# Three pairs of probability buffers instead of two, with GpSimd taking half of the remainders

## The diff under test

The three probability buffers hold three pairs (six tiles) each; `p_full` and `p_lo` share one place, so that a remainder is written over its full value. GpSimd makes the remainder of every pair's second tile, after VectorE has made that of the first. A pair's matmuls with the values stand at the end of an odd slot, five slots behind, instead of at the start of an even slot, four behind. `copy_u` stands ahead of the exponential, two slots later than before, and the transfers, reciprocals and additions that follow it are moved with it. The waits that protect the buffers are changed accordingly.

```diff
--- before.py
+++ after.py
@@ -123,9 +123,11 @@
 
     TILE = T * 4
     p_place, pf_place, halves_place, attnT_place = take(8 * TILE), take(4 * TILE), take(4 * TILE), take(8 * TILE)
-    p_hi = at("p_hi", [P, 4, T], p_place)
-    p_lo = at("p_lo", [P, 4, T], p_place + 4 * TILE)
-    p_full = at("p_full", [P, 4, T], pf_place)
+    PAIRS = 3
+    assert pf_place == p_place + 8 * TILE
+    p_hi = at("p_hi", [P, 2 * PAIRS, T], p_place)
+    p_full = at("p_full", [P, 2 * PAIRS, T], p_place + 2 * PAIRS * TILE)
+    p_lo = at("p_lo", [P, 2 * PAIRS, T], p_place + 2 * PAIRS * TILE)
     u_place = take(2 * TILE)
     u_sb = at("u_sb", [VW, 2, T], u_place)
     rows = at("rows", [P, 2, T], u_place)
@@ -253,7 +255,7 @@
                        + [(32, "recip", 0, 0), (46, "recip", 0, 1), (62, "recip", 0, 2), (14, "recip", -1, 3)])
 
         ATTN_AT = [{37: (0, 0), 51: (0, 1)}, {3: (-1, 2), 18: (-1, 3), 47: (0, 0), 54: (0, 1)}]
-        RECIP_AT = {23: (0, 0), 39: (0, 1), 55: (0, 2), 7: (-1, 3)}
+        RECIP_AT = {25: (0, 0), 41: (0, 1), 57: (0, 2), 9: (-1, 3)}
 
 
         STACK_LATE = {45: [(1, 0)], 47: [(1, 1)], 48: [(1, 2)], 49: [(1, 3)], 57: [(1, 4)], 58: [(1, 5)], 60: [(1, 6)]}
@@ -292,7 +294,7 @@
         MOD_BANK = [[ps[7][:, 0:KD * NB], ps[6][:, 0:KD * NB]], [ps[7][:, h * KD * NB:(h + 1) * KD * NB] for h in range(2)]]
 
 
-        POOL_KT = [(), ()]
+        POOL_KT = [(1, 3), (1, 3)]
         ADD_HALVES_AT = {27: (0, 0), 43: (0, 1), 59: (0, 2), 11: (-1, 3)}
         MOMENTS_AT, ROWS_AT = 15, {16: 0, 17: 1, 19: 2, 20: 3}
         RESID_AT = {3: 0, 7: 1, 13: 2, 17: 3}
@@ -313,6 +315,11 @@
 
         def splits_on_pool(n):
             return n % SUB in POOL_KT[n // 64]
+
+        def p_tiles(m):
+
+            first = 2 * ((m + 2) % PAIRS)
+            return slice(first, first + 2)
 
         def pair_split(eng, m):
 
@@ -465,7 +472,7 @@
 
                 def attend(b, live, tau):
 
-                    rel, h, kt0 = lagging(tau, 4)
+                    rel, h, kt0 = lagging(tau, 5)
                     for kt in (kt0, kt0 + 1) if rel in live else ():
                         n = 64 * (b + rel) + SUB * h + kt
                         pair_split(pe, n // 2)
@@ -479,9 +486,10 @@
                                 wait(pe, max_done, 32 * NB)
                         if kt == 0 and h % 8 == 0:
                             wait(pe, v_lo, 4 * (b + rel) + 2 + h // 4)
-                        pe.matmul(u_bank(NH * (b + rel) + h)[0:VW, :], r(v_op[:, kt, h, :]), r(p_hi[:, kt, :]),
+                        tile = p_tiles(n // 2).start + kt % 2
+                        pe.matmul(u_bank(NH * (b + rel) + h)[0:VW, :], r(v_op[:, kt, h, :]), r(p_hi[:, tile, :]),
                                   start=(kt == 0), stop=False)
-                        pe.matmul(u_bank(NH * (b + rel) + h)[0:VW, :], r(v_op[:, kt, h, :]), r(p_lo[:, kt, :]),
+                        pe.matmul(u_bank(NH * (b + rel) + h)[0:VW, :], r(v_op[:, kt, h, :]), r(p_lo[:, tile, :]),
                                   start=False, stop=(kt == TT - 1)).then_inc(av_done, 1)
 
                 def up(i, parts=range(KD)):
@@ -521,8 +529,6 @@
                             for e in range(2):
                                 pe.matmul(ST[e][:], r(stack[0:97, 1, t % RING, (s + e) * P:(s + e + 1) * P]),
                                           r(stack[0:97, 0, t % RING, :]), start=True, stop=True).then_inc(st_ready, 1)
-                        if tau % 2 == 0:
-                            attend(b, live, tau)
                         rel, h = (t + 4) // NH, (t + 4) % NH
                         if rel in live and tau % 2 == 0:
 
@@ -565,6 +571,8 @@
                             condition(1, h, k)
                         if b == -1 and tau in T_TURN_AT:
                             turn_condition(1, T_TURN_AT[tau])
+                        if tau % 2:
+                            attend(b, live, tau)
                         if b == NB - 1 and tau in UP_AT:
                             up(*UP_AT[tau])
 
@@ -611,11 +619,11 @@
 
                 for i in range(STEPS + 1):
                     if i == 0:
-                        attend(NB, {-1}, 0)
+                        attend(NB, {-1}, 1)
                     if UP_AT[63][0] < i + 1 < STEPS:
                         up(i + 1)
                     if i == 1:
-                        attend(NB, {-1}, 2)
+                        attend(NB, {-1}, 3)
                     if i:
                         down(i - 1)
                     if i == SPREAD_STEP:
@@ -728,19 +736,18 @@
                                 if f == 0:
                                     act.wait_ge(mod_done, 2)
                                 modulate_second(b + rel, f, f_bank(f))
-                        if 0 in live and tau % 2 == 0:
-
-                            m, pair = 32 * b + tau // 2, slice(tau % 4, tau % 4 + 2)
-                            wait(act, st_ready, 2 * m + 2)
-                            pair_split(act, m - 2)
-                            act.activation(p_full[:, pair, :], st_pair[:], ACT.Exp, scale=SCALE).then_inc(full_done, 1)
-                            wait(act, full_done, m + 1)
-                            wait(act, av_done, 2 * m - 2)
-                            act.activation(r(p_hi[:, pair, :]), p_full[:, pair, :], ACT.Copy).then_inc(exp_done, 1)
-                        if s == 2:
-                            rel, h = (0, t - 1) if t >= 1 else (-1, NH - 1)
+                        if s == 0:
+                            rel, h = (0, t - 2) if t >= 2 else (-1, t + NH - 2)
                             if rel in live:
                                 copy_u(b + rel, h)
+                        if 0 in live and tau % 2 == 0:
+
+                            m = 32 * b + tau // 2
+                            wait(act, st_ready, 2 * m + 2)
+                            wait(act, av_done, 2 * (m - PAIRS + 1))
+                            act.activation(p_full[:, p_tiles(m), :], st_pair[:], ACT.Exp, scale=SCALE).then_inc(full_done, 1)
+                            wait(act, full_done, m + 1)
+                            act.activation(r(p_hi[:, p_tiles(m), :]), p_full[:, p_tiles(m), :], ACT.Copy).then_inc(exp_done, 1)
                         if b == -1 and tau in T_COPY_AT:
                             copy_condition(1, T_COPY_AT[tau])
                         if b == -1 and tau in W_SPLIT_AT:
@@ -772,12 +779,12 @@
 
 
                 for i in range(STEPS):
-                    if i == 1:
-                        copy_u(NB - 1, NH - 1)
+                    if i < 2:
+                        copy_u(NB - 1, NH - 2 + i)
                     wait(act, h_ready, i + 1)
                     wait(act, hid_lo, i - 1)
                     if i < 2:
-                        pair_split(act, 32 * NB - 2)
+                        wait(act, av_done, 2 * (32 * NB - 2))
                     act.activation(hid_full[:, i % 2, :], HB[i % 2][:], ACT.Gelu,
                                    bias=vec[:, col["b1"] + i % KF:col["b1"] + i % KF + 1]).then_inc(gelu_done, 1)
                     if i in ATTN_STEP:
@@ -865,7 +872,8 @@
                     rel, h, kt = lagging(tau, 2)
                     n = 64 * (b + rel) + SUB * h + kt
                     if rel in live and tau % 2 == 0:
-                        mine = slice(kt, kt + 2 - splits_on_pool(n + 1))
+                        mine = p_tiles(n // 2)
+                        mine = slice(mine.start, mine.stop - splits_on_pool(n + 1))
                         wait(dve, exp_done, n // 2 + 1)
                         dve.tensor_tensor(r(p_lo[:, mine, :]), p_full[:, mine, :], p_hi[:, mine, :],
                                           ALU.subtract).then_inc(split_dve, 1)
@@ -993,7 +1001,7 @@
                         wait(dve, gelu_done, i + 1)
                         downs(dve, i - 1)
                         if i < 2:
-                            wait(dve, av_done, 64 * NB - 2 + 2 * i)
+                            wait(dve, av_done, 2 * (32 * NB - 2 + i))
                         dve.tensor_copy(r(hid[:, 2 * (i % 2) + HI, :]), hid_full[:, i % 2, :]).then_inc(hid_hi, 1)
                         wait(dve, hid_hi, i + 1)
                         dve.tensor_tensor(r(hid[:, 2 * (i % 2) + LO, :]), hid_full[:, i % 2, :],
@@ -1059,8 +1067,10 @@
                     rel, h, kt = lagging(tau, 1)
                     n = 64 * (b + rel) + SUB * h + kt
                     if rel in live and splits_on_pool(n):
+                        tile = p_tiles(n // 2).start + 1
                         wait(pool, exp_done, n // 2 + 1)
-                        pool.tensor_tensor(r(p_lo[:, kt, :]), p_full[:, kt, :], p_hi[:, kt, :],
+                        wait(pool, split_dve, n // 2 + 1)
+                        pool.tensor_tensor(r(p_lo[:, tile, :]), p_full[:, tile, :], p_hi[:, tile, :],
                                            ALU.subtract).then_inc(split_pool, 1)
 
                 def split_weight(n, h):
@@ -1206,7 +1216,7 @@
```

(2 more changed lines are left out.)

## The computation

```python
xn = _layernorm(x, ln1_w, ln1_b)
shift_a, scale_a = jnp.split(t_emb @ wt_attn + bt_attn, 2, axis=-1)
xn = _modulate(xn, shift_a, scale_a)
q = (xn @ wq + bq).reshape(B, S, H, hd).transpose(0, 2, 1, 3)
...
scores = jnp.einsum('bhqd,bhkd->bhqk', q, k) / math.sqrt(hd)
attn = jax.nn.softmax(scores, axis=-1)
out = jnp.einsum('bhqk,bhkd->bhqd', attn, v)
out = out.transpose(0, 2, 1, 3).reshape(B, S, D)
x = residual + (out @ wo + bo)
residual = x
xn = _modulate(_layernorm(x, ln2_w, ln2_b), shift_f, scale_f)
h = jax.nn.gelu(xn @ w1 + b1, approximate=False)
x = residual + (h @ w2 + b2)
```

## The kernel as it stood

| what | before |
|---|---|
| time, median of 3 runs | 474.0 us |
| the profiled execution: time, span of its slowest core | 472.71 us, 471.2 us |
| spans of the 8 cores | 463.7 to 471.2 us |
| busy in the span: TensorE, VectorE, ScalarE, GpSimd | 434.9, 311.4, 248.3, 82.5 us |
| busy from 60 to 300 us: TensorE, VectorE, ScalarE, GpSimd | 224.2, 205.4, 181.6, 33.4 us |
| granted TensorE clock of that core, mean | 0.978 |
| the chain that ended last: TensorE, DMA, VectorE, issue, ScalarE | 72, 7, 6, 6, 5% |

### Profiler output for the unedited kernel

The page is one execution under the profiler, slowest core; times in us unless marked ns, Lnnn a source line. Parts: engine busy times, 40 slices in busy tenths (PEclk is TensorE's granted clock), DMA queues, the critical chain, the costliest instruction groups (busy, mean ns, idle before and its releaser), DMA issues.

```text
span 471.2 us, 7164 instructions; the slowest of 8 cores (463.7 to 471.2 us)
## 1 busy us (share of the span) xinstructions
PE 434.9 (92%) x1926; PEld 320.6 (68%) x1926; DVE 311.4 (66%) x408; ACT 248.3 (53%) x328; POOL 82.5 (18%) x81
## 2 busy tenths in 40 slices
PE   5876899999899988999997779999998999999997
PEld 5255156677577755877763547888886888888885
DVE  2351469989998886779889985654538764334423
ACT  0443038789887876678678983522222533333310
POOL 5258000131020202402021101050094000000000
PEclk9889699999999999899999999999999999999999
DMA  7799253253406165341604132732112335332102
GB/s 191 257 203 266 67 124 106 51 126 81 103 15 140 43 128 132 87 96 31 135 20 124 46 86 83 225 115 70 66 46 89 105 119 185 110 110 89 46 0 89
DMA packets 28533, 49.52 MB, mean 105 GB/s; under 512 B 6608, under 2 KB 6736, under 8 KB 28496
## 3 DMA queue, kind: packets, MB, share of 16 engines
q1 hardware_dynamic: 28496, 49.08, 39.0%
HBM read 29.92 MB, written 2.10 MB: 68 GB/s over the span
## 4 chain that ended last, share of the span: by engine, by line
PE 72%; DMA 7%; DVE 6%; issue 6%; ACT 5%; SPq 4%; POOL 0%; DVEq 0%; ACTq 0%; POOLq 0%
PE ps L500 16%; PE st_pair L604 9%; PE s_pair L604 9%; PE ps L444 7%; PE s_pair L533 5%; PE ps L482 4%; PE ps L396 4%; PE st_pair L522 4%; DMA stack<-staging 4%; PE ps L484 4%; PE ps L454 4%; DMA wt_raw_attn<-wt_attn 2%; SPq L1207 2%; PE st_pair L418 2%; PE ps L418 2%
## 5 line engine op out<-in xcount | busy, mean ns | idle before, releaser
L905 DVE TENSOR_REDUCE neg_max<-s_pair 128x2 f32<-128x1024 f32 x64 | 78.2, 1221 | 34.0 <-PE s_pair L533 33.5
L870 DVE TENSOR_TENSOR p_lo<-p_full,p_hi 128x1024 fp32r<-128x1024 f32 x64 | 79.1, 1237 | 0.2 <-ACT p_hi L739 0.2
L736 ACT ACTIVATE p_full<-st_pair 128x1024 f32<-128x1024 f32 x64 | 65.4, 1022 | 19.5 <-PE st_pair L522 18.1
L739 ACT ACTIVATE p_hi<-p_full 128x1024 fp32r<-128x1024 f32 x64 | 67.9, 1061 | 12.1 <-PE ps L484 3.7
L997 DVE CAST p_hi<-p_full 128x512 fp32r<-128x512 f32 x32 | 15.3, 479 | 63.2 <-PE s_pair L604 59.9
L482 PE MATMUL ps<-p_hi,v_op 128*65 128x512 f32 x120 | 47.6, 397 | 8.3 <-ACT u_sb L691 6.2
L661 ACT ACTIVATE w_ring<-raw 128x512 fp32r<-128x512 f32 x58 | 35.7, 628 | 35.3 <-PE s_pair L604 26.2
L781 ACT ACTIVATE p_full<-ps,vec 128x512 f32<-128x512 f32 x32 | 21.9, 686 | 60.6 <-PE ps L500 60.6
L604 PE MATMUL st_pair<-w_ring,p_hi 128*128 128x512 f32 x192 | 48.8, 390 | 1.1 <-DVE p_hi L999 1.1
L500 PE MATMUL ps<-xnT,w_ring 128*128 128x512 f32 x192 | 47.7, 394 | 1.6 <-ACT p_full L781 1.3
L533 PE MATMUL s_pair<-stack 96*128 96x512 f32 x128 | 42.7, 416 | 6.7 <-DMA stack<-staging 5.7
(11 more groups left out here) (137 smaller groups left out, 561.4 us busy)
## 6 DMA issues: line engine op xcount, KB each, us to landing
raw<-w SPq DMA_DIRECT2D x64, 256.0 KB, 2.8
stack<-staging SPq DMA_DIRECT2D x96, 128.0 KB, 2.4
halves<-u_sb SPq DMA_DIRECT2D x56, 64.0 KB, 2.0
wt_raw_attn<-wt_attn SPq DMA_DIRECT2D x4, 512.0 KB, 10.0
wt_raw_ffn<-wt_ffn SPq DMA_DIRECT2D x4, 512.0 KB, 16.6
xz<-x_part SPq DMA_DIRECT2D x2, 1024.0 KB, 7.1
xz<-x_part SPq DMA_DIRECT2D x2, 512.0 KB, 5.8
w_raw_k<-wk SPq DMA_DIRECT2D x2, 512.0 KB, 13.5
```

The lines of the kernel that those rows point to most:

```text
L736: act.activation(p_full[:, pair, :], st_pair[:], ACT.Exp, scale=SCALE).then_inc(full_done, 1)
L739: act.activation(r(p_hi[:, pair, :]), p_full[:, pair, :], ACT.Copy).then_inc(exp_done, 1)
L870: dve.tensor_tensor(r(p_lo[:, mine, :]), p_full[:, mine, :], p_hi[:, mine, :], ALU.subtract).then_inc(split_dve, 1)
L905: dve.tensor_reduce(neg_max[:, h // 2 % 2, h % 2, s:s + 2], s_pair[:], AX.X, ALU.max, negate=True).then_inc(max_done, 1)
```

## A guess before measuring

The prediction took TensorE, about 93% busy in the attention passes, to set the pace, with about 16 us of waits. Of 11.5 us touched it counted 8.5: 474.0 - 8.5 = 465.5 us, range 460 to 473 us.

## Timing with the edit

The edit cost 4.6% of the run time.

The kernel became slower: 496.0 us, the median of 4 runs (495.15 to 498.16), against 474.6 us for the kernel before (4 runs); the ratio is 1.0458, with a 95% interval of 1.0415 to 1.0500. The forecast was 465.5 us. In all that follows a time is the median of all runs of a kernel, while a ratio and its interval leave out the few runs in which the cores of one die showed a lower clock and took longer.

A forecast was written before the change was run, and what follows sets the result against it.

The forecast's parts named there:

- The three waits, 11.5 us in all, go nearly whole: TensorE's attention waits: 6.2 us copy out (expected to go nearly whole), 2.9 us remainders, 2.4 us exponential freeing the score bank.
- Of 11.5 us, 8.5 us come back as time: Whole kernel: 8.5 us saved, the rest kept by collisions, stack transfers and TensorE's full load; 474.0 to 465.5 us.
- What the diff moved along with the copy out is harmless: Reciprocals and transfers moved with the copy out: left unstated in the prediction, with no term and no size.
- VectorE saves nearly 40 us: VectorE's share of 64 remainders falls from 1.23 us to about half, some 0.6 us each, mostly off the path.
- GpSimd's pieces end in time, at 1.28 us each: GpSimd's 64 remainder pieces behind VectorE, about 1.28 us each, finish within a slack of over 3 us before being read.
- The way to the slower side: collisions of GpSimd and VectorE, 478 us: Most GpSimd pieces delay VectorE's SBUF work about 1.1 us, maxima and evacuations come late; near 478 us; slower at 0.11.
- The clock: TensorE's granted clock: the prediction gave it no term and no size.

## Review

### Why the prediction was wrong

**The cause of the outcome.** The kernel became 4.6% slower because the change made the reciprocals of the softmax sums two slots later, while the spreads, the matmuls with which TensorE brings the reciprocals onto the rows of a group's four heads, stayed where they were. With the reciprocals alone put back, the kernel after took 475.4 us (1.0049 of the kernel before); with the reciprocals alone made late, the kernel before took 486.3 us (1.0301). The lateness reached TensorE by a queue: SyncE issues its transfers one after another, the next transfer of sums waits for the reciprocals and holds all of SyncE's transfers behind it, and the rows of reciprocals are issued behind transfers that they went ahead of before; with two buffers of sums, which takes this wait away and leaves the order, the kernel after took 477.8 us (1.0122). GpSimd made it worse, since it worked off a remainder of 1.3 us before it took up the reciprocals: with all remainders on VectorE, and the reciprocals late, the loss was 2.46% instead of 4.58%, while with the reciprocals early the same work of GpSimd cost nothing that shows (1.0049 with it, 1.0087 without). These shares overlap and are not to be added.

**Step by step.**

- *The three waits, 11.5 us in all, go nearly whole.* For the copy out (6.2 to 0.2 us) and the exponential (2.4 to 0.5 us) right; that for remainders (2.9 us) became 2.3 us in the kernel after, and 3.5 us with the reciprocals put back.
- *Of 11.5 us, 8.5 us come back as time.* Wrong even without the late reciprocals. With them put back, 7.3 us of the 11.5 are gone, but TensorE's waits sum to 16.5 us against 15.9 us before: others took the place, above all for the maxima's reduction (0.9 to 4.1 us), for the normalised rows of the second layer norm (0.6 to 2.3 us), for the maxima's row (none to 1.9 us) and for the projections' staging tile (none to 1.2 us). The wait for the reduction is 7.0 us with all remainders on VectorE. A likely reason is the new order: the matmuls for the maxima now follow the scores directly, and those with the values, which had stood between them, come last. In the kernel before with only the reciprocals late this wait stayed at 0.9 us, so it comes with another part of the change; which part was not tested. A wait taken off TensorE is no gain until the wait behind it is known.
- *What the diff moved along with the copy out is harmless.* This is the step that failed. The prediction's sum gave no term to the two-slot shift of the reciprocals, and no reason for leaving it out; by itself the shift cost 3.0%. Its price could be estimated from the trace before. In one group the rows' transfer was issued at 162.93 us and the spread came at 170.20, so 7.3 us between, of which the landing takes about 2.7 us (after, transfer at 179.94 and spread at 182.69, with TensorE standing for it). The slack was some 4.5 us. Two slots are about 3.4 us (before, 14 slots lie between the spreads at 120.26 and 144.34 us, 1.72 us each), and 3.97 us of stack transfers, issued from 164.38 us on behind the rows, stand ahead of them once they come two slots later: 7.4 us, which is over the slack. In the kernel after it was more. From the reciprocals to the rows' transfer it took 7.43 us instead of 3.89, since GpSimd began 1.7 us later and more transfers went ahead; and from the reciprocals until TensorE was ready for the spread there were 5.54 us (182.69 - 4.64 - 172.51) instead of 11.16, so the two slots and what else drew the two together were worth 5.6 us here, not 3.4. Together 9.2 us against 4.5 us of slack give the stop of 4.64 us.
- *VectorE saves nearly 40 us.* Its remainders took 79.1 us before and 47.3 after, so 31.8 us; the half was 0.74 us in the mean (median 0.69), not 0.62. In all it lost only 18.9 us, so other instructions of VectorE grew by 12.9 us. Off the path, as said: no gain came of it (1.0049 with GpSimd's half, 1.0087 without, the reciprocals early in both).
- *GpSimd's pieces end in time, at 1.28 us each.* The length was right, 1.30 us; in time they were mostly, as TensorE still stood 2.3 us for them in 3 stops in the kernel after. But the pieces were priced only for their own reader, not for the instruction behind them in GpSimd's queue.
- *The way to the slower side: collisions of GpSimd and VectorE, 478 us.* The side was right by luck, since the mechanism was not, and the time was 496.0 us. Collisions are there, as the last section shows, but with the reciprocals early GpSimd's half made no difference that could be told (1.0049 with it, 1.0087 without it, overlapping intervals).
- *The clock* had no term. Waits of 11.5 us more came with 22.5 us more of span: after each of the five longest stops (2.15 to 4.64 us) the granted clock of the 8 us window around or behind its end was between 0.57 and 0.81.

### What to carry to other kernels

When a diff shifts a chain of small instructions by a slot or two, follow that chain to the place where the busiest engine waits for it, and take the slack from the trace before the big terms are counted: here 4.5 us of slack stood against 7.4 us that could be read off beforehand, and 9.2 us as it came. A queue that is worked off in order turns one wait into the lateness of everything behind it, so look for what a transfer waits for and what stands behind that transfer; a second buffer of 8 KB removed three quarters of the loss (1.0458 to 1.0122). Work given to an idle engine makes that engine late for what it did at once before.

### What the runs showed of the hardware

**A stop costs about double.** In the kernel after, TensorE stood 2.78 us until 124.47 us, and the granted clock over 124 to 132 us was 0.60; the spacing of its matmuls there was 0.43 us where it is 0.23 us at full clock. After a stop of 2.15 us, until 270.65 us, it was 0.79 over 268 to 276 us. Against the kernel before, 11.5 us more of waits came with 22.5 us more of span; where only the reciprocals of the kernel before were made late, 7.1 us more of waits came with 12.2 us more of span. The Trainium skill, in "TensorE: Matmul & The Clock Gate", section "HAM oscillation — how this bites in real kernels", tells of matmul stretches that start at the lower clock after a wait for a DMA; the trace agrees, with both stops ending on a transfer.

**VectorE and GpSimd hardly subtract side by side from SBUF.** With the split and the transfer of the reciprocals put ahead in GpSimd's and SyncE's queues, and all else as after, VectorE's half of a remainder took 3.20 us instead of 0.69 us, beside two operations of GpSimd, in the one place where it was longest:

```profile
282.18 3.20 DVE L878 TENSOR_TENSOR p_lo<-p_full,p_hi 128x512 fp32r<-128x512 f32 x1
...
282.34 1.26 POOL L1073 TENSOR_TENSOR p_lo<-p_full,p_hi 128x512 fp32r<-128x512 f32 x1
...
283.56 1.27 POOL L1094 TENSOR_TENSOR third_halves<-third_halves 128x512 f32<-128x512 f32 x1
```

3.20 - 1.26 - 1.27 = 0.67 us, about the time that it takes alone. The maximum over PSUM was 1221 ns in the mean with 64 more GpSimd operations as well as without. The Trainium skill, in "SBUF — State Buffer", section "Terms", says that the two engines share a port pair to SBUF which one of them holds for its whole instruction while the other is blocked; these rows agree.
